# Another order of the values, transposes and weight pieces where two rounds of an attention kernel meet

**Profile.** The page is one execution under the profiler, slowest core; times in us unless marked ns, Lnnn a source line. Parts: engine busy times, 40 slices in busy tenths (PEclk is TensorE's granted clock), DMA queues, the critical chain, the costliest instruction groups (busy, mean ns, idle before and its releaser), DMA issues.

```text
span 1365.0 us, 31346 instructions
## 1 busy us (share of the span) xinstructions
PE 1291.4 (95%) x7602; PEld 1039.2 (76%) x7602; DVE 782.3 (57%) x1537; ACT 632.1 (46%) x1723; POOL 666.2 (49%) x718
## 2 busy tenths in 40 slices
PE   3879999998999999998999999998999999999898
PEld 2668888887887788887887878887788888888655
DVE  7656555556665555556666555656665555655422
ACT  4434554444464444444554444445555444454311
POOL 3454455555444545654445455554545655544500
PEclk9889999999999999999999999999999999999999
DMA  7865666686666666676766665566766655555511
GB/s 235 263 186 152 176 170 169 170 230 167 198 198 160 170 167 175 168 210 178 198 200 169 169 180 154 162 193 199 215 191 181 178 157 161 165 161 144 167 39 62
DMA packets 361775, 238.42 MB, mean 175 GB/s; under 512 B 309794, under 2 KB 314530, under 8 KB 356291
## 3 DMA queue, kind: packets, MB, share of 16 engines
q1 hardware_dynamic: 258336, 149.86, 37.9%
q0 software_dynamic: 24832, 67.27, 17.4%
q10 hardware_dynamic: 78530, 20.62, 6.6%
HBM read 220.79 MB, written 14.68 MB: 173 GB/s over the span
## 4 chain that ended last, share of the span: by engine, by line
PE 80%; DVE 5%; issue 5%; ACT 4%; ACTq 3%; DMA 1%; POOL 1%; DVEq 0%; SPq 0%; POOLq 0%
PE psum L1056 17%; PE psum L1071 15%; PE psum L1041 10%; PE psum L1006 6%; PE psum L1007 6%; PE psum L1008 6%; PE psum L1112 4%; PE psum L1113 4%; PE psum L1114 4%; PE psum L1073 2%; ACT probs_sb L546 2%; PE psum L1157 2%; ACTq L539 2%; PE psum L1124 2%; PE psum L1016 1%
## 5 line engine op out<-in xcount | busy, mean ns | idle before, releaser
L411 POOL DMA_INDIRECT vv_sb<-v,rows_now_sb x512 | 545.6, 1066 | 228.3 <-issue 123.7
L831 DVE CUSTOM_DVE_ANT_0 sc_sb<-psum,mask_sb 128x544 f32<-128x544 f32 x256 | 184.9, 722 | 319.0 <-PE psum L1073 298.0
L558 ACT COPY pT_sb<-psum 128x640 f32<-128x640 f32 x256 | 176.6, 690 | 300.0 <-PE psum L1041 161.9
L1056 PE MATMUL psum<-vv_sb,pT_sb 128*128 128x128 f32 x2048 | 278.2, 279 | 4.5 <-DVE o_nat_sb L923 4.5
L1071 PE MATMUL psum<-kT_sb,qT_sb 128*128 128x512 f32 x512 | 266.5, 603 | 15.7 <-DVE bias_sb L831 11.5
L1056 PEld LDWEIGHTS psum<-vv_sb,pT_sb 128*128 128x128 f32 x2048 | 250.9, 193 | 9.3 <-DVE o_nat_sb L923 8.0
L546 ACT ACTIVATE probs_sb<-sc_sb,bias_sb 128x544 f32<-128x544 f32 x256 | 192.8, 753 | 107.8 <-DVE bias_sb L831 107.8
L1041 PE MATMUL psum<-ident_sb,probs_sb 128*128 128x128 f32 x1280 | 192.6, 282 | 16.9 <-ACT probs_sb L546 16.9
L1073 PEld LDWEIGHTS psum<-kT_new_sb,qT_sb 128*128 128x128 f32 x512 | 98.4, 192 | 124.5 <-issue 124.5
L393 POOL TENSOR_SCALAR varr_sb<-ssq_sb 128x10 f32<-128x10 f32 x32 | 7.0, 218 | 366.2 <-ACT qrope_sb L500 366.0
L1006 PE MATMUL psum<-w_hi_sb,x_hi_sb 128*128 128x512 f32 x384 | 160.0, 417 | 14.5 <-DVE w_lo_sb L670 14.5
(11 more groups left out here) (128 smaller groups left out, 1728.1 us busy)
## 6 DMA issues: line engine op xcount, KB each, us to landing
kT_sb<-kT SPq DMA_DIRECT2D x1552, 32.0 KB
wq_in_sb<-wq SPq DMA_DIRECT2D x32, 1024.0 KB, 6.8
kT_sb<-kT ACTq DMA_DIRECT2D x496, 32.0 KB
x_in_sb<-xT SPq DMA_DIRECT2D x32, 256.0 KB
vv_sb<-v,rows_now_sb POOLq DMA_INDIRECT x512
acc_sb<-stream SPq DMA_DIRECT2D x32, 256.0 KB
stage_sb<-wo SPq DMA_DIRECT2D x8, 1024.0 KB, 6.7
stream<-acc_sb SPq DMA_DIRECT2D x32, 256.0 KB, 3.3
```

Source lines behind the costliest of these rows:

```text
L411: po.indirect_dma_start(out=vv[:, b, c, :], out_offset=None, in_=t["v"], in_offset=bass.IndirectOffsetOnAxis(ap=rows_now[:, b, c:c + 1], a ...
L558: nc.scalar.copy(pT[:, j % 2, :], psum[:, 512 * PT:512 * PT + PCOLS]).then_inc(s["pt_sb"], 1)
L831: nc.vector.tensor_tensor_reduce(out=sc[:, i % 2, :], in0=psum[:, 512 * SC:512 * SC + KEYS], in1=mask[:, i // GH % 2, :], scale=-SCALE, sc ...
L1056: ins = mm(bank(O)[:, D * (j % HALF):D * (j % HALF + 1)], pT[:, j % 2, P * c:P * (c + 1)], vals, start=(c == 0), stop=(c == CH))
```

**Timings so far.**

- median of 3 runs: 1368.56 us (1365.86 to 1371.45)
- profiled execution: its own time, span: 1366.81 us, 1365.0 us
- mean granted TensorE clock: 0.989 of full speed
- busy share: PE, PEld, DVE, ACT, POOL: 95%, 76%, 57%, 46%, 49%
- chain that ended last, by engine: PE 80%, DVE 5%, issue 5%, ACT 4%, ACTq 3%
- transfer of one delta matrix (`wq_in_sb<-wq`, 1024 KB): 6.8 us from issue to landing, median

**Task.**

```python
q = rope(rmsnorm(x @ Wq.T)); k = rope(rmsnorm(x @ Wk.T)); v = x @ Wv.T   # 32 heads, 8 key heads, D = 128
k_all = concat([k_cache[block_table], k]); v_all = concat([v_cache[block_table], v])   # 512 + 32 keys
probs = softmax(where(valid, q @ k_all.T * SCALE, -1e30))
x = x + (probs @ v_all) @ Wo.T
...
dW = einsum('i,ijk->jk', scale * wscale, wq) + dot(scale, wzp)   # 32 matrices of 512 x 512 integers
x = x + x @ (weight + dW).T + b
...
```

**Change tried.** TensorE runs the values of the seventh pair before the last transposes of the round instead of after the queries and new keys, and the values of the last pair before the next round's first scores instead of after them. The fourth weight piece of a new group moves from step 7 to the end of the round, and the pieces on VectorE come after the projection's work of their step. The first round's output weights are split at step 7 instead of 5 and its delta is added at the round's end. The transfers of the weights stand ahead of the delta's in a round.

```diff
-W_AT = ({1: (0, 1), 3: (2,), 7: (3,)}, {1: (4, 5)})
+SEAM = PAIRS + 2
+W_AT = ({1: (0, 1), 3: (2,), SEAM: (3,)}, {1: (4, 5)})
...
-FIRST_WO_AT = {5: (0, 1), SEAM: (2, 3)}
+FIRST_WO_AT = {7: (0, 1), SEAM: (2, 3)}
@@ SyncE, load_round
+                for load_part, g, part in early:
+                    load_part(g, part)
                 if new is None:
                     load_deltas(m - 1)
-                for load_part, g, part in early:
-                    load_part(g, part)
@@ ScalarE, end of round_
                     exponentials(n + 1, 0)
+                for piece in weights.get(SEAM, ()):
+                    act.wait_ge(s[f"w_part{piece // HALVES}"], 16 * new)
+                    split_weights(piece)
@@ VectorE, round_
-                    if i == (PAIRS if first else 1):
-
-                        if not first:
-                            v.wait_ge(s["dw_done"], n)
-                        v.wait_ge(s["wq_loaded"], 16 * (n + 1))
-                        wflat = wT[:].rearrange("p k n -> p (k n)")
-                        nc.vector.scalar_tensor_tensor(wflat, wq_in[:], dscale[:, bass.ds(n, 1)], wflat, ALU.mult, ALU.add).then_inc(s["dw_done"], 1)
+                    if i == 1 and not first:
+                        v.wait_ge(s["dw_done"], n)
+                        take_delta(n)
...
-                    for piece in weights.get(i, ()):
-                        v.wait_ge(s["w_hi_done"], new * (3 * HALVES) + (piece + 1))
-                        split_weights(piece)
...
                         multiply(n + 1, 0, rope)
                         add(n + 1, 0)
+                    for piece in weights.get(i, ()):
+                        v.wait_ge(s["w_hi_done"], new * (3 * HALVES) + (piece + 1))
+                        split_weights(piece)
...
                 low_outputs(n, 1)
+                for piece in weights.get(SEAM, ()):
+                    v.wait_ge(s["w_hi_done"], new * (3 * HALVES) + (piece + 1))
+                    split_weights(piece)
+                if first:
+                    take_delta(n)
+
+            def take_delta(n):
+                v.wait_ge(s["wq_loaded"], 16 * (n + 1))
+                wflat = wT[:].rearrange("p k n -> p (k n)")
+                nc.vector.scalar_tensor_tensor(wflat, wq_in[:], dscale[:, bass.ds(n, 1)], wflat, ALU.mult, ALU.add).then_inc(s["dw_done"], 1)
@@ TensorE, round_
                     if i == PAIRS:
+                        values(n, PAIRS - 2)
                         transpose_probs(n, PAIRS - 1)
                         if not last:
                             queries(n + 1)
                             new_keys(n + 1, first)
+                    if i >= 2 and i != PAIRS:
+                        values(n, i - 2)
                     if i == PAIRS + 1 and not last:
                         scores(n + 1, 0)
-                    if i >= 2:
-                        values(n, i - 2)
```

More of the change, by code:

```diff
@@ L55 @@
 HALVES = 2
-W_AT = ({1: (0, 1), 3: (2,), 7: (3,)}, {1: (4, 5)})
+SEAM = PAIRS + 2
+W_AT = ({1: (0, 1), 3: (2,), SEAM: (3,)}, {1: (4, 5)})
 KEYS_AT = {0: range(0, 6), 1: range(6, 11), 2: range(11, 16)}
-SEAM = PAIRS + 2
 WO_AT = {2: (0, 1), SEAM: (2, 3)}
-FIRST_WO_AT = {5: (0, 1), SEAM: (2, 3)}
+FIRST_WO_AT = {7: (0, 1), SEAM: (2, 3)}
 WAVES = TILES // WAVE
```

**After the run.** The edit saved 1.3% of the run time.

The changed kernel takes 1349.64 us (median of 4 runs, 1348.87 to 1350.62), the kernel before beside it 1367.21 us (1362.26 to 1371.45): a ratio of 0.9873, 95% interval 0.9838 to 0.9909, 17.6 us less. The profiled execution took 1350.62 us, its span 1348.8 us. TensorE is busy for 95% of the span as before; its busy time fell by 6.9 us (1291.4 to 1284.5), the rest of the 16.2 us by which the span is shorter was idle.

What follows compares the result with a forecast made beforehand. TensorE is busy for 95% of the span, so only its waits can be won: seams 5, boundaries 3 and first round 4 us sum to 12 of 1368.6 us, predicting 1357 us, range 1347 to 1370.

Steps and rivals of the forecast that it cites:

- the group boundaries: Three group boundaries: 5.1 us won each from the weight piece's wait, less the late delta's stall and slow clock; net 3 us.
- the seams: Ordinary round seams: seventh values fill TensorE's 0.46 us wait, the cast comes 0.3 us late; 28 seams give 5 us.
- the first round: First round: 4.5 us outputs wait goes, 4.8 us output weights wait shortens, less some 2 us new waits; 4 us.
- this term: Group boundary: the weight piece's 2.30 us TensorE wait and slow scores, with 1.2 us at the seam; 5.1 us, three times.
- The step that failed: Group boundary: delta lands 6.8 us after issue, third pair masked late; TensorE loses 2.5 us stall and 1.6 us slow clock.
- The strongest way to no gain: Every seam's issuing takes 0.3 us more and the delta lands after 9 us, giving 1372 us; no chance of its own.

**Why the prediction was right, and where its terms were off.**

The prediction said 1357 us, range 1347 to 1370, and faster; it was 1349.6 us. The direction was right, the sizes weren't: 3, 5 and 4 us were forecast for the group boundaries, the seams and the first round, and 7.9, 3.2 and 2.0 us were measured by putting each back alone. That the time lies in the range is in part luck: the boundaries gave about 5 us more than forecast, the seams and the first round about 2 us less each, and 4.5 of the 17.6 us fall to no single part.

**The group boundaries: the main cause, mis-sized.** The largest part of the 17.6 us comes from one thing: at the three group boundaries VectorE takes the third weight piece (the prediction calls it the second) behind the projection's work of its step and not ahead of it. With that order alone put back the kernel took 1360.64 us, 11.0 us more, with an interval of the ratio (0.9926 to 0.996) wholly above that of the change (0.9838 to 0.9909). Between two kernels that both have the fourth piece back at step 7, the order made 8.2 us (1357.51 and 1349.28). Before, VectorE stood 3.67 to 3.86 us in front of that piece until ScalarE had cast it, the next masks came late, and TensorE waited 2.1 to 2.3 us and in two of the three then ran its next matrix products slowly. The prediction saw this and gave it 5.1 us a time with the wait at the seam; these rounds were 5.35, 5.25 and 3.89 us longer than an ordinary one, so this term was nearly right.

The step that failed is the one after it: it set 4.1 us a time against that for the delta, whose transfer now waits for the fourth piece, 2.5 us of stall and 1.6 us of slow clock. VectorE did wait 4.9 to 5.7 us for the delta at each boundary, but TensorE waited 1.06, 1.30 and 0.55 us, and at full clock, and the rounds in which it did were 1.0 to 1.7 us longer than an ordinary one. The delta was used 5.5 to 6.1 us after its issue instead of the 6.8 and more assumed, and TensorE had the output projection and a projection to run meanwhile. With the fourth piece alone back in step 7, where the delta lands in time, the kernel took 1349.28 us: beside the new order, its move costs as much as it gives.

**The seams: mechanism right, their number off.** The forecast was that the seventh values fill the 0.46 us wait for the last exponential, that the first scores come later, that ScalarE's issuing of the four copies then holds the second cast of outputs by 0.3 us, and that 0.19 us a seam remain, 28 times. All of the chain showed: the waits for the exponential fell from 16.9 to 0.6 us in all, the cast came 0.97 us behind the start of the transposes of outputs instead of 0.64, and the output projection now waits mostly 0.24 to 0.31 us in ordinary rounds. What remains is 0.31 us (38.50 to 38.19). But it isn't had 28 times: with the seam alone put back the time rose by 3.2 us and not by 9. In the first round of each new group the split of the output weights stands at the same seam and the round is 0.5 us longer for it, and at the program's end, where no projection follows the first scores to cover the later outputs, TensorE waits 2.25 us for them instead of 1.06. That the issuing holds the cast was shown with the copies issued behind it: the cast came 0.63 us behind the transposes again, and the waits at the output projection fell from 29 to 5. The time rose to 1373.43 us all the same, for the issuing then held up the next exponential.

**The first round: most of it given back.** The forecast gave 4 us: the wait for the outputs gone, the one for the output weights shorter, some new waits at the round's end. The first output projection did come 8.6 us sooner in the trace, but the next one then took 7.5 us longer to come. The sum left out SyncE's order of issue: since the first delta is added only at the round's end, the second delta's transfer waits that long, and the keys of the second round are issued behind it, so that TensorE waits 6.60 us for keys. With the whole first round put back that wait was gone, and the kernel took 1351.61 us, 2.0 us more, with runs that overlap those of the changed kernel. The Trainium skill says in "DMA: Bandwidth & Descriptors", section "Anatomy of one DMA — SWDGE (gpsimd) path", that the engines that move the data do not wait on semaphores, and that such a wait happens on the issuing sequencer. That section is about transfers issued by GpSimd; for SyncE's the trace agrees: the keys' first issue is at 88.03 us, behind the delta's at 86.44, and was at 81.85 in the kernel before.

**The strongest way to no gain** was longer issuing at the seam and a delta that lands after 9 us. Neither came: the four issues took 2.46 us as before, and the delta was there 6 us after its issue.

The three parts put back one by one sum to 13.1 of 17.6 us. The other 4.5 us were not isolated. The parts are not independent, and the clock is not the same in every run: with the pieces put back and the new seam kept, TensorE's wait for the new queries in the round ahead of a group's last was 0.62 us against 1.12 in the kernel before, and the clock fell behind the wait for the mask at one boundary instead of two. The runs of the kernel before alone scatter by 9 us.

**What to carry to other kernels.**

In this kernel VectorE, standing in front of a piece of background work, held up the step's own work behind it; put such work behind the step's own work, where the wait for its input is mostly over (3.86 us became 0.68 here), before looking for time elsewhere. When a wait is filled by reordering, follow the chain to the next point where the engine needs the reordered result, and count the rounds in which the gain is really had: rounds that carry extra work at that point may lose. On SyncE's queue a transfer that waited for a buffer held back the keys issued behind it (6.60 us of TensorE's time), so an addition that is moved later in a round can move the queue behind it too. And where two changes meet in the same rounds, put them back together as well as one by one: here 11.0 and -0.4 us made 7.9.

**What the runs showed of the hardware that was not expected.**

TensorE's clock did not follow the length of a wait alone. Granted clock in windows (the columns are the stretch, its length, the busy time of PE, PEld, DVE, ACT and POOL with the number of instructions, the granted clock as a share of full speed, the share of the transfer engines and GB/s), for the kernel before, during the wait, behind it and later:

```profile
622.40:624.70 2.30, 0.06 (x1) 0.00 (x0) 2.27 (x6) 1.42 (x7) 0.00 (x0) 0.95 0.32 70
624.70:627.90 3.20, 3.14 (x9) 2.11 (x10) 2.32 (x5) 1.43 (x6) 1.35 (x2) 0.50 0.29 65
627.90:631.00 3.10, 3.10 (x25) 2.62 (x24) 2.73 (x9) 1.53 (x4) 2.19 (x3) 1.00 0.60 151
```

and for the changed kernel behind the wait of 1.30 us:

```profile
644.80:646.50 1.70, 1.62 (x9) 1.14 (x10) 1.70 (x7) 0.84 (x2) 0.00 (x0) 1.00 0.53 157
```

The same nine matrix products took 3.2 us at 0.50 (1.2 GHz) and 1.7 us at 1.00 (2.4 GHz), so a wait of 2.30 us cost 1.5 us more than itself. Yet a wait of 2.11 us at another boundary of the kernel before was followed by a pair at full clock (1.13 us), and one of 2.37 us in the kernel with the weight pieces' order and place put back by one of 1.12 us, while in that same kernel one of 2.00 us was followed by a pair of 2.02 us:

```profile
938.73 1.13 PE L1071 MATMUL psum<-kT_sb,qT_sb 128*128 128x512 f32 x2 [2.11 <-DVE bias_sb L831]
```

```profile
306.51 2.02 PE L1080 MATMUL psum<-kT_sb,qT_sb 128*128 128x512 f32 x2 [2.00 <-DVE bias_sb L834]
...
618.86 1.12 PE L1080 MATMUL psum<-kT_sb,qT_sb 128*128 128x512 f32 x2 [2.37 <-DVE bias_sb L834]
```

The fall can also come after the wait is over. In the changed kernel's first round a wait of 3.62 us ended at 46.48 us; the pair behind it took 1.10 us at full clock, and the granted clock fell to 0.50 only behind that:

```profile
46.48 1.10 PE L1080 MATMUL psum<-kT_sb,qT_sb 128*128 128x512 f32 x2 [3.62 <-DVE bias_sb L834]
```

```profile
45.00:47.90 2.90, 1.42 (x7) 0.98 (x8) 2.54 (x8) 1.32 (x3) 2.01 (x2) 1.00 0.60 156
47.90:51.00 3.10, 3.10 (x16) 3.00 (x15) 2.91 (x10) 1.53 (x4) 1.89 (x2) 0.50 0.60 147
```

So the same wait can cost 1.5 us more in one place than in another, and a difference of that size between two traces need not come from the change.

The Trainium skill describes these two levels in "TensorE: Matmul & The Clock Gate", section "Part 1: The HAM clock gate"; the windows at 0.50 and 1.00 agree.
